# Moving part of the routing stage's work into the scan stage, with the scan's decay in SBUF and half of the rows parked in HBM

## The chip, the cores and the metric

The kernel is written in Bass for one core of a Trainium2 chip: the engines PE (TensorE), DVE (VectorE), ACT (ScalarE), POOL (GpSimd) and SP (SyncE), each with its own instruction queue, and 16 DMA engines. The metric is the device time of one execution in microseconds (us); the median of several runs counts, and lower is better.

## The reference

One layer on `x` of 8 batches x 1024 rows x 256 columns, fp32: a selective state-space scan as the first half and a mixture of experts with a shared expert as the second, each behind a layer norm and added to `x`.

```python
x = x + attn(layernorm(x))
x = x + ffn(layernorm(x))

# attn: for every batch, D = 256 channels, N = 8 states
dt = soft_clamp(softplus(x @ W_dt.T + b_dt), 0.001, 0.1, 0.5)
for t in range(L):
    dA = exp(soft_clamp(dt[t] * A, -8, 8, 0.5))      # tanh inside
    h = h * dA + (dt[t] * x[t]) * B[t]
    if t % 10 == 0:
        h = h * min(20 / norm(h), 1)
    y[t] = sum_n(h * C[t]) + D_param * x[t]

# ffn: 15 experts, the best 3 of each row; and one shared expert for all rows
scores = softmax(x @ gate_w.T)                       # best three, renormalised
y = sum of weight_e * fc2_e(gelu(g_e) * h_e * mult_e)
ys = s_fc2(gelu(gs) * xs * s_mult)                   # hs = x @ s_fc1.T + b, split in xs and gs
```

## The kernel before

Rows are worked in 16 groups of 512 (four tiles of 128), two groups to a batch. The stages follow each other with a barrier between them.

The load stage (0 to 149 us) normalises each group, turns it so that channels lie on partitions, projects it to dt, B and C, and stores the skip rows `x_skip` and the rows of B and C (`bc_rows`) to HBM. The turned rows and dt of all eight batches stay on chip in two arenas of SBUF, `arena_x` and `arena_dt`. DVE's `times_d` (L300), POOL's `rstds` (from L243), `add_skip` (L256) and `add_log` (L263) belong to it.

The scan stage (149 to 604 us) runs 64 units, one for each batch and state. In a unit ACT makes the decay in two steps, tanh (L513) and exp (L519); the exp is written into four banks of PSUM. POOL multiplies dt * x with the broadcast row of B into a ring of three `state` buffers in two halves (L591), and adds squares for the norm check (L579). DVE scans both halves of the channels (L670) with the decay as one input and the state buffer as the other:

```python
h = state[j % STATES][:, k, :]
dve.tensor_tensor_scan(h, decay(k), h, 0.0, ALU.mult, ALU.add).then_inc(scanned, 1)
```

PE turns the states back in eight pieces (L615); DVE multiplies five of them by C and adds them (`add_y`, L680), ACT scales the other three (`scale_y`, L528) and PE sums these in PSUM. SP loads one row of B for each unit (`load_b`, three buffers), the skip rows, and stores the finished rows to `x_mid`. Once per batch POOL multiplies x by dt (L572). If a norm had passed its bound, a slower path would run instead; with these inputs it doesn't.

The routing stage (604 to 1101 us) reads `x_mid` again, normalises it (L1348), stores it as `x_norm` for the experts, turns it (L1239), forms the logits (L1248), finds the three best and ranks the rows, and runs the shared expert: its first product in 64 slots `q`, four for each group (`fc1`, L1281 and L1286), gelu on ACT (L1362), the gated product on DVE (L1505), the second product (`fc2`, L1295), whose result DVE adds to the rows (L1517). Where each row goes is written as one-hot matrices by DVE (`hots`, L1487 and L1491), multiplied by row numbers on POOL (L1225) and placed by PE (`place`, L1271). The order of all this on each engine is written out by slots of `q`. The experts' weights w1 and w2 are loaded in pieces meanwhile; DVE scales w2 (L1523). Last in the stage are short tables on DVE.

The expert stage (1101 to 1758 us) gathers rows of `x_norm`, runs 208 tiles through the experts and adds their results. The change doesn't touch it.

Of the kernel before, what the change touches and what calls it, by code (L numbers as in the profile page):

```python
# [14 lines left out]
P = 128  # L15
# [17 lines left out]
def model_kernel(nc, x, W_dt_t, b_dt, W_bc_t, A_log, D_param, gate_t, fc1_t, fc1_b, mult_t, fc2_t,  # L33
# [26 lines left out]

    bc_rows = nc.dram_tensor("bc_rows", (2 * N, TOK), F32, kind="Internal").ap()
    choice_out = nc.dram_tensor("choice_out", (TOK * SLOTS + XT * P, D), F32, kind="Internal").ap()

    with ExitStack() as ctx:
# [73 lines left out]
        GN = GT * P  # L138
        with ExitStack() as part:
# [9 lines left out]
            weights_part = ExitStack()  # L149

            def sb(name, shape, dt=F32):
                return weights_part.enter_context(nc.sbuf_tensor(name, shape, dt))

            wdt = sb("wdt", [P, KD, D])
            wbc = sb("wbc", [P, KD, 2 * N])
            dbc = sb("dbc", [P, D])
            bdt = sb("bdt", [P, KD])
            one_col = sb("one_col", [P, 1])
            load_part = ExitStack()

            def sb(name, shape, dt=F32):
                return load_part.enter_context(nc.sbuf_tensor(name, shape, dt))

            CH = GT * P
            xin = [sb(f"xin{c}", [P, GT, D]) for c in range(4)]
            xn = [sb(f"xn{s}", [P, GT, D]) for s in range(2)]
            dx = [sb(f"dx{s}", [P, GT, D]) for s in range(2)]
            stats = [sb(f"stats{s}", [P, GT, 6]) for s in range(2)]
            meanvar = [sb(f"meanvar{s}", [P, GT, 2]) for s in range(2)]
            rstd = [sb(f"rstd{s}", [P, GT]) for s in range(2)]  # L170
            minus_mean = [sb(f"minus_mean{s}", [P, GT]) for s in range(2)]
            off = [sb(f"off{s}", [P, GT]) for s in range(2)]
            mag = [sb(f"mag{s}", [P, KD, CH]) for s in range(2)]
            bc = [sb(f"bc{c}", [2 * N, CH]) for c in range(4)]
            bc_kept, bc_sent = sem("bc_kept"), sems("bc_sent", 4)
            mean_turned, off_made = sem("mean_turned"), sem("off_made")

            c_loaded = sem("c_loaded")
            c_made = sem("c_made")
            c_a = sem("c_a")  # L180
            x_loaded, skip_stored = sems("x_loaded", 4), sems("skip_stored", 4)
            projected, mag_made, e_made, l_made, pos_made, sp_made, c_turned, c_kept = [sem(n) for n in (
                "projected", "mag_made", "e_made", "l_made", "pos_made", "sp_made", "c_turned", "c_kept")]
            (stats_made, aggregated, eps_added, rstd_made, xn_made, xn_turned, xT_written, dx_made,
             skip_made) = [sem(n) for n in (
                 "stats_made", "aggregated", "eps_added", "rstd_made", "xn_made", "xn_turned", "xT_written", "dx_made",
                 "skip_made")]

            with nc.Block() as block:
                @block.sync  # L190
                def _(sp):
                    sp.dma_start(wdt[:], W_dt_t.rearrange("(k p) e -> p k e", p=P)).then_inc(c_loaded, 16)
                    sp.dma_start(wbc[:], W_bc_t.rearrange("(k p) n -> p k n", p=P)).then_inc(c_loaded, 16)
                    sp.dma_start(dbc[:], D_param.partition_broadcast(P)).then_inc(c_loaded, 16)
                    with nc.allow_non_contiguous_dma(reason="small constants, once"):
                        sp.dma_start(bdt[:], b_dt.rearrange("(k p) -> p k", p=P)).then_inc(c_loaded, 16)
                    sp.dma_start(a_neg[:], A_log.rearrange("(k p) n -> p k n", p=P)).then_inc(c_loaded, 16)

                    def load(g, c):
                        sp.dma_start(xin[c][:], group_rows(x_rows, g)).then_inc(x_loaded[c], 16)  # L200

                    for c in range(4):
                        load(c, c)

                    def store_bc(j, c):
                        sp.wait_ge(bc_kept, j + 1)
                        sp.dma_start(bc_rows[:, ds(j * CH, CH)], bc[c][:]).then_inc(bc_sent[c], 16)

                    def step(it, c, g):
                        if not isinstance(g, int) or g > 3:  # L210
                            store_bc(g - 4, c)
                        sp.wait_ge(skip_made, g + 1)
                        sp.dma_start(group_rows(x_skip, g), xin[c][:]).then_inc(skip_stored[c], 16)
                        sp.wait_ge(skip_stored[c], (g - c) * 4 + 16)
                        if not isinstance(g, int) or g + 4 < GROUPS:
                            load(g + 4, c)
                    for g in range(GROUPS):
                        step(g // 4, g % 4, g)
                    for j in range(GROUPS - 4, GROUPS):
                        store_bc(j, j % 4)  # L220
                    for c in range(4):
                        sp.wait_ge(bc_sent[c], 4 * GROUPS)

                @block.gpsimd
                def _(pool):
                    pool.memset(ident[:], 0.0).then_inc(c_made, 1)
                    pool.memset(ones[:], 1.0).then_inc(c_made, 1)
                    pool.memset(minus_half[:], -0.5).then_inc(c_made, 1)
                    pool.memset(half[:], 0.5).then_inc(c_made, 1)
                    pool.memset(tanh_bias[:], -DT_MID * SHARP / (DT_HALF + 1e-8)).then_inc(c_made, 1)  # L230
                    pool.memset(one_col[:], 1.0).then_inc(c_made, 1)
                    pool.memset(dt_mid[:], DT_MID).then_inc(c_made, 1)
                    pool.iota(iota_i[:], pattern=[[1, E]], base=0, channel_multiplier=0).then_inc(c_made, 1)
                    pool.wait_ge(c_made, 8)
                    pool.affine_select(out=ident[:], in_=ident[:], compare_op=ALU.not_equal, fill=1.0,
                                       base=0, pattern=[[-1, P]], channel_multiplier=1).then_inc(c_made, 1)
                    pool.tensor_copy(expert_no[:], iota_i[:]).then_inc(c_made, 1)

                    def rstds(g, s):
                        pool.wait_ge(aggregated, g + 1)  # L240
                        wait(pool, xn_made, g - 1)
                        settle(pool)
                        pool.tensor_scalar(rstd[s][:], meanvar[s][:, :, 1], EPS, None, ALU.add).then_inc(eps_added, 1)  # L243
                        pool.wait_ge(eps_added, g + 1)
                        pool.tensor_scalar(minus_mean[s][:], meanvar[s][:, :, 0], -1.0, None, ALU.mult)\
                            .then_inc(mean_turned, 1)
                        pool.tensor_tensor(rstd[s][:], rstd[s][:], minus_half[:].to_broadcast([P, GT]), ALU.pow)\
                            .then_inc(rstd_made, 1)
                        pool.wait_ge(mean_turned, g + 1)
                        pool.wait_ge(rstd_made, g + 1)  # L250
                        pool.tensor_tensor(off[s][:], minus_mean[s][:], rstd[s][:], ALU.mult).then_inc(off_made, 1)

                    def add_skip(g, c):

                        pool.wait_ge(dx_made, g + 1)
                        pool.tensor_tensor(xin[c][:], xin[c][:], dx[c % 2][:], ALU.add).then_inc(skip_made, 1)  # L256

                    def add_log(j, s):
                        pool.wait_ge(pos_made, j + 1)
                        pool.wait_ge(l_made, j + 1)  # L260
                        settle(pool)
                        dt_j = dtT[:, :, ds(j * CH, CH)]
                        pool.tensor_tensor(dt_j, dt_j, mag[s][:], ALU.add).then_inc(sp_made, 1)  # L263

                    rstds(0, 0)

                    def step(it, c, g):
                        if g + 1 < GROUPS:
                            rstds(g + 1, (g + 1) % 2)
                        if g > 0:  # L270
                            add_skip(g - 1, (c - 1) % 4)
                        if g > 2:
                            add_log(g - 3, 1 - c % 2)
                    for g in range(GROUPS):
                        step(g // 4, g % 4, g)
# [6 lines left out]
                def _(dve):  # L282
# [40 lines left out]
                    def step(it, c, g):  # L323
                        s = c % 2
                        if g > 3:
                            keep_c(g - 4)
# [1599 lines left out]
```

## Time and profile before

| | us |
|---|---|
| median of 3 runs | 1761.89 |
| lowest and highest run | 1759.91, 1762.81 |
| the profiled execution | 1759.98 |
| its span, first to last instruction | 1758.4 |

The rows further down come from one profiled execution. A row for a group of instructions gives line, engine, operation, what is written and what is read (buffer numbers left out), shapes, and how often; then busy us in all, the mean in ns, and the engine's idle time just before them with what ended it. L12 is line 12 of the kernel before. Spans on POOL are rough, and ends of matmuls are modelled.

### The profile page before, as it was taken

How to read it: one execution, taken by the hardware profiler on the slowest of the kernel's cores; microseconds unless marked ns; L12 is line 12 of the kernel's file. 1: busy time of each engine (PE TensorE's matmuls, PEld its weight loads, DVE VectorE, ACT ScalarE, POOL GpSimd, SP SyncE). 2: the span in 40 equal slices, each digit the busy share in tenths (PEclk: the TensorE clock that was granted, in tenths of full speed). 3: DMA queues.
4: the chain of work that ended last, by engine and by line, in shares of the span. 5: the costliest groups of instructions: out<-in, count | busy, mean ns of one | idle time of the engine just before them, and what ended most of it. 6: DMA issues, size and time to landing. Idle time of an engine off the chain costs nothing. (4 is left out here: it accounts for less than half of the span.)

```text
span 1758.4 us, 25217 instructions
## 1 busy us (share of the span) xinstructions
PE 1504.8 (86%) x6120; PEld 953.5 (54%) x6120; DVE 1150.1 (65%) x2349; ACT 855.0 (49%) x1467; POOL 991.3 (56%) x835
## 2 busy tenths in 40 slices
PE   6893677776766569999999998899999999999995
PEld 3342444544544346666666666466666666666663
DVE  5664999999999654646465556345666666666665
ACT  6887989899898521221121211333434333333332
POOL 6896887888788332212121110566666666666662
PEclk9996888889799879999999999899999999999998
DMA  3333233233333154442121131323444545445454
GB/s 141 137 113 134 85 120 122 107 98 129 121 120 108 60 170 151 151 139 73 66 78 60 49 127 64 123 88 135 160 165 154 172 148 176 149 154 170 153 170 145
DMA packets 74193, 219.11 MB, mean 125 GB/s; under 512 B 14544, under 2 KB 15568, under 8 KB 73936
## 3 DMA queue, kind: packets, MB, share of 16 engines
q1 hardware_dynamic: 49840, 145.29, 24.5%
q0 software_dynamic: 19968, 54.55, 9.0%
q10 hardware_dynamic: 4256, 17.71, 3.0%
q8 instruction: 60, 0.98, 0.2%
q14 instruction: 69, 0.57, 0.1%
HBM read 147.78 MB, written 69.73 MB: 124 GB/s over the span
## 5 line engine op out<-in xcount | busy, mean ns | idle before, releaser
L1753 PE MATMUL bank<-arena_dt,xgT 128*128 x832 | 393.7, 596 | 0.1
L591 POOL TENSOR_TENSOR state<-arena_x,b_all 128x1024 f32<-128x1024 f32 x128 | 301.6, 2367 | 66.9 <-issue 64.4
L615 PE MATMUL bank<-ident,state 128*128 128x128 f32 x1024 | 202.3, 332 | 148.4 <-ACT scaled L528 71.2
L1718 POOL DMA_INDIRECT choice_out<-ye,ids x208 | 205.7, 989 | 163.7 <-DVE ye L1853 160.4
L670 DVE TENSOR_TENSOR_SCAN state<-bank,state 128x1024 f32<-128x1024 f32 x128 | 291.5, 2278 | 5.0 <-POOL state L591 4.9
L1225 POOL TENSOR_TENSOR b<-b,choice_no 128x768 f32<-128x768 f32 x32 | 68.1, 2127 | 349.8 <-DVE b L1487 349.8
L615 PEld LDWEIGHTS bank<-ident,state 128*128 128x128 f32 x1024 | 157.2, 211 | 199.4 <-DVE state L670 112.4
L1839 DVE TENSOR_TENSOR hid<-bank,arena_x 128x512 f32<-128x512 f32 x208 | 143.8, 691 | 183.3 <-PE bank L1753 183.3
L1709 POOL DMA_INDIRECT xg<-x_norm,tokens x208 | 202.3, 973 | 70.6 <-issue 60.9
L1819 ACT ACTIVATE gluT<-bank 128x256 f32<-128x256 f32 x208 | 79.7, 383 | 321.8 <-PE bank L1762 314.1
L1770 PE MATMUL bank<-arena_x,gluT 128*128 x832 | 213.9, 380 | 0.0
L1753 PEld LDWEIGHTS bank<-arena_dt,xgT 128*128 128x128 f32 x832 | 142.7, 191 | 100.7 <-issue 100.6
L1362 ACT ACTIVATE sgel<-bank,sb 128x512 f32<-128x512 f32 x64 | 44.0, 687 | 285.3 <-PE bank L1281 279.8
L519 ACT ACTIVATE bank<-tanh_z 128x1024 f32<-128x1024 f32 x128 | 131.7, 1029 | 39.3 <-DVE state L670 37.6
L680 DVE SCALAR_TENSOR_TENSOR y_acc<-bank,c_tok,y_acc 128x256 f32<-128x256 f32 x320 | 134.4, 469 | 23.7 <-PE bank L615 23.4
L1770 PEld LDWEIGHTS bank<-arena_x,gluT 128*128 128x128 f32 x832 | 141.9, 190 | 10.7
L1853 DVE TENSOR_TENSOR ye<-bank,b 128x256 f32<-128x256 f32 x208 | 88.3, 424 | 84.0 <-PE bank L1770 83.3
L513 ACT ACTIVATE tanh_z<-arena_dt,a_neg 128x1024 f32<-128x1024 f32 x128 | 139.4, 1138 | 0.1
L1281 PE MATMUL bank<-xnT,sw 128*128 128x512 f32 x256 | 124.4, 609 | 6.3 <-issue 6.3
L1286 PE MATMUL bank<-xnT,sw 128*128 128x512 f32 x256 | 120.8, 594 | 0.7 <-DVE sglu L1505 0.7
L1762 PEld LDWEIGHTS bank<-ident,glu 128*128 128x128 f32 x416 | 58.4, 141 | 110.6 <-issue 106.1
L1505 DVE SCALAR_TENSOR_TENSOR sglu<-bank,sb,sgel 128x512 f32<-128x512 f32 x64 | 47.7, 745 | 104.6 <-PE bank L1286 104.6
(197 smaller groups left out, 2356.4 us busy)
## 6 DMA issues: line engine op xcount, KB each, us to landing
b_all<-bc_rows SPq DMA_DIRECT2D x64, 512.0 KB, 3.7
y_in<-choice_out SPq DMA_DIRECT2D x32, 768.0 KB, 5.0
xin<-in_x SPq DMA_DIRECT2D x16, 512.0 KB, 3.5
x_skip<-xin SPq DMA_DIRECT2D x16, 512.0 KB, 2.6
y_acc<-x_skip SPq DMA_DIRECT2D x8, 1024.0 KB, 6.7
x_mid<-y_acc SPq DMA_DIRECT2D x8, 1024.0 KB, 6.5
arena_x<-x_mid SPq DMA_DIRECT2D x16, 512.0 KB, 4.4
xm<-x_mid SPq DMA_DIRECT2D x16, 512.0 KB, 3.3
```

What stands on the lines that cost most here:

```text
L513: last = act.activation(tanh_z[:, k, :], dtT4[:, k, b, :], ACT.Tanh, scale=a_neg[:, k, n:n + 1])
L519: act.activation(decay(k), tanh_z[:, k, :], ACT.Exp, scale=DA_HALF / SHARP).then_inc(decay_made, 1)
L591: pool.tensor_tensor(state[j % STATES][:, :, here], gT[:, :, b, here], b_all[j % BUFS][:, here].unsqueeze(1).to_broadcast([P, KD, TH]), AL ...
L615: last = pe.transpose(bank[:, TURN + (BY_PE * j + q) % 2, i * D + k * P:i * D + (k + 1) * P], state[j % STATES][:, k, t // GT * CH + t % G ...
L670: dve.tensor_tensor_scan(h, decay(k), h, 0.0, ALU.mult, ALU.add).then_inc(scanned, 1)
L680: last = dve.scalar_tensor_tensor(y_acc[b % 2][:, t, :], bank[:, TURN + (BY_PE * j + q) % 2, i * D:(i + 1) * D], c_tok[:, b * TB + t, n:n ...
L1281: last = pe.matmul(bank[:, 2 * (q % 2), :], sw1[:, k, FS + i * P:FS + (i + 1) * P], xT_j[:, k, :], start=(k == 0), stop=(k == KD - 1))
L1709: pool.indirect_dma_start(out=xg[c][:], out_offset=None, in_=x_norm, in_offset=bass.IndirectOffsetOnAxis(ap=tokens[:, j:j + 1], axis=0))\
L1718: pool.indirect_dma_start(out=choice_out, out_offset=bass.IndirectOffsetOnAxis(ap=ids[:, j:j + 1], axis=0), in_=ye[c][:], in_offset=None). ...
L1753: last = pe.matmul(bank[:, 2 + s, :], xgT[s][:, k, :], w1[:, k, ds(e_no * (2 * F), 2 * F)], start=(k == 0), stop=(k == KD - 1))
L1770: last = pe.matmul(bank[:, 6 + s, 0:D], gluT[s][:, k, :], w2[:, k, ds(e_no * D, D)], start=(k == 0), stop=(k == F // P - 1))
L1839: dve.tensor_tensor(hid[s][:], bank[:, 2 + s, :], b1[:, ds(e_no * (2 * F), 2 * F)], ALU.add).then_inc(hid_made, 1)
```

## The change

The scan stage takes over, for groups 0 to 12 (`EARLY` = 13), the second layer norm, the turn, the logits and the first product of the shared expert. These run in units 10 to 63, a quarter of a group in each unit. The two halves of the first product, one with its bias, are written to a new tensor in HBM, `hid_rows`, and the routing stage loads them from there in a ring of four buffers. The normalised rows are stored to `x_norm` from the scan stage. Groups 13 to 15 are done in the routing stage as before, one slot of their first product in each of twelve groups' turns.

To make room, only four batches (`KEEP` = 4) lie on chip at a time: the load stage takes batches 4 to 7 first and parks them in HBM, and the scan stage loads each back when an earlier batch is done. The decay moves from PSUM into two buffers `z` in the arena, in place over the tanh, and the four banks that it had hold the first product, the logits and the turned rows. `y_acc` has three buffers.

The routing stage's order is rewritten: one round for each group. DVE does half of the gated products, POOL the other half, and POOL also adds the second bias to the rows and scales w2 and the shared expert's second weight, which DVE did. The slower path is given the same new outputs.

```diff
+                        def park(j):
+                            sp.wait_ge(xT_written, j + 1)
+                            sp.wait_ge(sp_made, j + 1)
+                            wait(sp, parked[j % 2], 32 * (j // 2))
+                            at = kept_at(j)
+                            sp.dma_start(x_parked[:, :, at], xs[:, :, at]).then_inc(parked[j % 2], 16)
+                            sp.dma_start(dt_parked[:, :, at], dts[:, :, at]).then_inc(parked[j % 2], 16)
...
+            z = [in_arena(arena_x, free_x, KD * T).rearrange("p (k t) -> p k t", k=KD) for _ in range(2)]
...
                     def exps(j, k):
-                        act.wait_ge(tanh_made, j + 1)
-                        wait(act, scanned, 2 * (j - 1) + k + 1)
-                        act.activation(decay(k), tanh_z[:, k, :], ACT.Exp, scale=DA_HALF / SHARP).then_inc(decay_made, 1)
+                        act.wait_ge(tanh_made, 2 * j + k + 1)
+                        act.activation(z[j % 2][:, k, :], z[j % 2][:, k, :], ACT.Exp, scale=DA_HALF / SHARP)\
+                           .then_inc(decay_made, 1)
...
-                        dve.tensor_tensor_scan(h, decay(k), h, 0.0, ALU.mult, ALU.add).then_inc(scanned, 1)
+                        dve.tensor_tensor_scan(h, z[j % 2][:, k, :], h, 0.0, ALU.mult, ALU.add).then_inc(scanned, 1)
...
+                    def fc1(q, h, done, kept):
+                        g, i = q // KS, q % KS
+                        pe.wait_ge(xnT_made, g + 1)
+                        wait(pe, kept, q)
+                        for k in range(KD):
+                            last = pe.matmul(bank[:, (GATE, XS)[h], :], sw1[:, k, (FS, 0)[h] + i * P:(FS, 0)[h] + (i + 1) * P],
+                                             xnT[g % 2][:, k, :], start=(k == 0), stop=(k == KD - 1))
+                        last.then_inc(done, 1)
...
+                        for q in slot_at(j):
+                            fc1(q, 0, gate_done, gate_kept)
                         turn(j, 2)
                         turn(j, 3)
+                        for q in slot_at(j):
+                            fc1(q, 1, x_done, x_kept)
                         turn(j, 4)
+                        for q in slot_at(j):
+                            if q % KS < 2:
+                                logits(q // KS, 2 * (q % KS))
+                        for g in group_at(j, TURNED):
+                            turn_xn2(g)
...
+                    def store_hid(q):
+                        sp.wait_ge(gate_kept, q + 1)
+                        sp.wait_ge(x_kept, q + 1)
+                        sp.dma_start(hid_rows[q], hid[q % HIDS]).then_inc(hid_stored[q % HIDS], 16)
...
+                    def load_hid(q):
+                        ring_free(sp, q)
+                        if q >= EARLY_SLOTS:
+                            e = q - EARLY_SLOTS
+                            sp.wait_ge(late_stored[e % 2], 16 * (e // 2 + 1))
+                        sp.dma_start(hid[q % HIDS], hid_rows[q]).then_inc(hid_loaded[q % HIDS], 16)
...
+                    for s in range(SLOTS_ALL):
+                        if s < GROUPS:
+                            glu(KS * s + 1)
+                            glu(KS * s + 3)
+                            add_bias(s)
+                        if 0 <= s - 2 < GROUPS:
+                            numbers(s - 2)
...
+                        if 0 <= s - 9 < 4:
+                            pool.wait_ge(w2_loaded, 16 * (1 + W2N))
+                            scale_w2(s - 9)
```

## Rows read from the trace of the kernel before

**Rows 1.** Windows of three stages; columns: busy us and instructions by engine, clock, DMA

```profile
149.00:604.00 455.00, 309.36 (x1312) 214.10 (x1312) 420.44 (x474) 398.89 (x529) 367.29 (x199) 0.86 0.32 109
604.00:633.20 29.20, 5.57 (x25) 5.12 (x25) 12.18 (x58) 4.38 (x6) 10.50 (x26) 0.55 0.70 242
633.20:1084.20 451.00, 435.50 (x1872) 286.01 (x1872) 243.17 (x758) 91.30 (x142) 90.78 (x83) 0.99 0.28 97
```

**Rows 2.** Single lines: duration ns min/median/max, first and last start us

```profile
L670 DVE TENSOR_TENSOR_SCAN state<-bank,state x128: 2265/2277/2291, 161.6 to 593.9; 128x1024 f32<-128x1024 f32 x128
...
L591 POOL TENSOR_TENSOR state<-arena_x,b_all x128: 2340/2368/2387, 156.8 to 583.4; 128x1024 f32<-128x1024 f32 x128
...
L300 DVE TENSOR_TENSOR dx<-xn,dbc x16: 1190/1352/3350, 15.2 to 127.0; 128x1024 f32<-128x1024 f32 x16
...
L243 POOL TENSOR_SCALAR rstd<-meanvar x16: 232/614/1167, 11.0 to 117.5; 128x4 f32<-128x4 f32 x16
```

**Rows 3.** Timeline, DVE and POOL, load stage and scan stage: start us, us

```profile
18.08 2.36 POOL L256 TENSOR_TENSOR xin<-xin,dx 128x1024 f32<-128x1024 f32 x1
18.17 3.35 DVE L300 TENSOR_TENSOR dx<-xn,dbc 128x1024 f32<-128x1024 f32 x1
20.52 1.09 POOL L243 TENSOR_SCALAR rstd<-meanvar 128x4 f32<-128x4 f32 x1
...
175.92 2.36 POOL L591 TENSOR_TENSOR state<-arena_x,b_all 128x1024 f32<-128x1024 f32 x1
176.60 2.28 DVE L670 TENSOR_TENSOR_SCAN state<-bank,state 128x1024 f32<-128x1024 f32 x1
```

**Rows 4.** Groups by line, scan stage

```profile
L591 POOL TENSOR_TENSOR state<-arena_x,b_all 128x1024 f32<-128x1024 f32 x128 | 301.6, 2367 | 66.9 <-issue 64.4 <-DVE arena_x L664 1.2 <-POOL arena_x L572 1.2
L670 DVE TENSOR_TENSOR_SCAN state<-bank,state 128x1024 f32<-128x1024 f32 x128 | 291.5, 2278 | 5.0 <-POOL state L591 4.9
...
L680 DVE SCALAR_TENSOR_TENSOR y_acc<-bank,c_tok,y_acc 128x256 f32<-128x256 f32 x320 | 134.4, 469 | 23.7 <-PE bank L615 23.4
L519 ACT ACTIVATE bank<-tanh_z 128x1024 f32<-128x1024 f32 x128 | 131.7, 1029 | 39.3 <-DVE state L670 37.6
...
L572 POOL TENSOR_TENSOR arena_x<-arena_x,arena_dt 128x1024 f32<-128x1024 f32 x15 | 35.5, 2366 | 6.5 <-ACT arena_dt L504 6.4
L579 POOL TENSOR_TENSOR state_sq<-state_sq,sq_one 128x206 f32<-128x206 f32 x56 | 35.0, 624 | 9.9 <-ACT sq_one L543 9.9
```

**Rows 5.** Timeline, PE in the routing stage: start us, us

```profile
815.25 1.85 PE L1248 MATMUL bank<-gate,xnT 128*128 128x15 f32 x16
...
820.47 1.88 PE L1281 MATMUL bank<-xnT,sw 128*128 128x512 f32 x4
...
822.19 1.88 PE L1286 MATMUL bank<-xnT,sw 128*128 128x512 f32 x4
...
824.58 1.54 PE L1271 MATMUL bank<-b 128*120 128x128 f32 x12 [0.51 <-POOL b L1225]
...
829.39 3.62 PE L1295 MATMUL bank<-sw,sglu 128*128 128x256 f32 x16
...
834.28 1.04 PE L1239 MATMUL bank<-ident,arena_x 128*128 128x128 f32 x8
```

**Rows 6.** DMA issues: count, KB each, median us from issue to landing

```profile
b_all<-bc_rows SPq DMA_DIRECT2D x64, 512.0 KB, 3.7
...
xm<-x_mid SPq DMA_DIRECT2D x16, 512.0 KB, 3.3
```

**Rows 7.** Groups by line, routing stage, and one of the expert stage (L1847)

```profile
L1847 DVE TENSOR_TENSOR glu<-hid,act_g 128x256 f32<-128x256 f32 x208 | 86.3, 415 | 1.1 <-ACT act_g L1807 1.0
...
L1225 POOL TENSOR_TENSOR b<-b,choice_no 128x768 f32<-128x768 f32 x32 | 68.1, 2127 | 349.8 <-DVE b L1487 349.8
...
L1487 DVE TENSOR_TENSOR b<-b,slot_block 128x768 f32<-128x768 f32 x32 | 30.4, 949 | 0.0
...
L1491 DVE TENSOR_TENSOR b<-b,column 128x720 f32<-128x720 f32 x32 | 28.8, 901 | 0.0
```

More of the change, by code:

```diff
@@ L597, in _ @@
                             times_dt(b + 1, n - 6)
+                        for g in group_at(j, ROOTED):
+                            rstds(g)
                     add_square(UNITS - 2)
@@ new lines, in add_bias, with glu @@
+                    def add_bias(j):
+                        pool.wait_ge(xm_loaded[j % 2], 16 * (j // 2 + 1))
+                        pool.tensor_tensor(xm[j % 2][:], xm[j % 2][:], sb2[:].unsqueeze(1).to_broadcast([P, GT, D]), ALU.add)\
+                            .then_inc(bias_in, 1)
+                    def glu(q):
+                        j, i = q // KS, q % KS
+                        pool.wait_ge(gelu_made, q + 1)
+                        wait(pool, o_done, 2 * (j - 1))
+                        pool.tensor_tensor(sglu[j % 2][:, i, :], hid[q % HIDS][:, 0, :], hid[q % HIDS][:, 1, :], ALU.mult)\
+                            .then_inc(glu_on_pool, 1)
@@ new lines, in fc1 @@
+                    def fc1(e):
+                        n, i = e // KS, e % KS
+                        pe.wait_ge(xnT_made, n + 1)
+                        for h, bank_no, done, kept in ((FS, 0, gate_done, gate_kept), (0, 1, x_done, x_kept)):
+                            wait(pe, kept, e)
+                            for k in range(KD):
+                                last = pe.matmul(bank[:, bank_no, :], sw1[:, k, h + i * P:h + (i + 1) * P],
+                                                 xnT[:, k, :], start=(k == 0), stop=(k == KD - 1))
+                            last.then_inc(done, 1)
@@ new lines, in _ @@
+                    for s in range(SLOTS_ALL):
+                        for n in late_at(s, 1):
+                            turn(n)
+                        for e in fc1_at(s):
+                            fc1(e)
+                        if s == GROUPS + 2:
+                            spread_blocks()
+                        if 0 <= s - 3 < GROUPS:
+                            place(s - 3, 0)
+                            place(s - 3, 1)
+                        if 0 <= s - 1 < GROUPS:
+                            fc2(s - 1, 0)
+                        if s < GROUPS:
+                            rank(s)
+                        if 0 <= s - 1 < GROUPS:
+                            fc2(s - 1, 1)
+                        for n in late_at(s, 2):
+                            logits(n)
```

1347 lines of the change are left out of this document (826 added, 521 removed).

## The prediction, made before the changed kernel ran

> **What bounds the kernel now.** I read the stages first, as windows [rows 1], then the groups by line of the stages that the change touches, then single instructions in the timeline. The scan stage (149 to 604 us) is DVE's: busy 420.4 of 455 us, ACT 398.9, POOL 367.3, PE only 309.4. One of its 64 units (one batch, one state) takes (596.2 - 161.6) / 63.6 = 6.83 us, from the first scan's start to the end of the last [rows 2]. The routing stage (633.2 to 1084.2 us) is PE's: busy 435.5 of 451 us, DVE 243.2, POOL 90.8. So the change moves PE work out of a stage that waits for PE into one where PE has 146 us to spare. That side of it is sound. The question is what the move does to DVE and POOL in the scan stage.
>
> The second thing to see is how DVE and POOL share SBUF. In the load stage POOL's L256 ran from 18.08 to 20.44; DVE's L300, a product of two SBUF tiles, was issued at 18.17 and ended at 21.52, after 3.35 us, where its shortest run took 1.19 [rows 2, 3]. It ended 1.08 us after POOL did: it had waited for the whole POOL instruction. POOL's next operation (L243, 0.23 us when free) then ended at 21.61, 0.09 after DVE's end: it waited too, and DVE, which had come first, went first. In the scan stage nothing of that is seen. At 175.92 and 176.60 a POOL product and a DVE scan lie over each other [rows 3], and over 128 scans the duration is 2265 to 2291 ns [rows 2]. The difference is the scan's operand: the decay lies in PSUM (`bank`), only the state in SBUF.
>
> **The change part by part.**
>
> *Decay in SBUF.* ACT's exponential now writes `z` in the arena, and the scan reads `z` and the state, both in SBUF, as L300 reads its two. The trace has no large scan of that form. Below: it waits for nobody, as its PSUM form does, and costs 0. Above: each scan and each POOL instruction that reads SBUF exclude each other. I take the upper end, because the nearest row by operands is L300, and what L300 and the present scan differ in is just the operand that is moved. Then the scan stage is a queue at one lock: scans 291.5 us, POOL's products 301.6, its 15 products with dt 35.5, its sums of squares 35.0 [rows 4], together 663.6. A handover saves 0.11 (1.19 - 1.08) on DVE's side and 0.14 (0.23 - 0.09) on POOL's, once for each of 128 scans: 32 us, leaving 632. DVE's other work (additions, copies out of PSUM) fits under POOL's holds: a unit has five additions of 0.47 [rows 4] and one new copy of about 0.7, 3.1 us, against POOL's 5.8 (372.1 / 64). For POOL's small layer norm operations of 13 groups (0.2 to 1 us each) and for moments when the lock lies idle I add 18: 650. What lies outside the rotation stays (455 minus 439.4, from 156.8, the first product, to 596.2): 16. The stage takes 666 us, **+211**. Ends, if the lock holds: 632 + 16 = 648 (+193), and 664 + 22 + 20 + 16 = 722 (+267).
> The Trainium skill (SBUF — State Buffer, section "Who interferes with whom") says that a DVE instruction with two SBUF inputs contends with a GpSimd instruction that reads SBUF, the loser blocking for the whole instruction; on L300 the trace agrees, 3.35 us for 1.19. By that rule the stage is the 666 us above, and by the scan's present row alone it would be the lock-free 555 below.
>
> *Work added to the scan stage.* 52 slots of the first shared product: eight matmuls of 128x512, issued every 0.43 us, two groups of four from 820.47 to 822.19 and on, so 3.44 us a slot, 179 us; 13 times the logits, 1.85 us, 24; 13 turns, 1.04, 14 [rows 5]: **217 us of PE**. PE then has 309.4 + 217 = 526 us, below 666, so under the lock it is hidden; without the lock it is the floor. ACT gets 52 copies of 512 columns, 13 of 1024 and 52 normalising operations of 256. None is wider than L519's 1024, 1.03 us [rows 4], so at most 120 us on top of 398.9: under 526, hidden. DVE's added 60 us or so stay under POOL's holds.
>
> *SP's queue.* The stores of products and rows and the batch loads wait for ACT and DVE. Behind them on SP lie the loads of `b_all`, 3.7 us to landing [rows 6]. POOL needs them two units later, 13 us at 6.83 a unit: hidden. If a store waited longer than about 9 us, POOL's products would come late next.
>
> *Load stage.* 16 more stores of 512 KB, and on SP a wait for POOL's `add_log` of a group, which POOL does before the `add_skip` for which SP waits anyway. The buffers' next use is four groups away. I take +3 (0 to +8).
>
> *Routing stage.* It loses the 217 us of PE, so PE's floor is 435.5 - 217 = 218 us. But add_bias, half of the gated products and the scaling of w2 go to POOL, which shares SBUF with DVE there too. The lock's sum for 16 groups is made of DVE's comparisons 30.4 + 28.8; POOL's L1225 68.1; add_bias on POOL 16 x 2.37 (1024 columns, as L591) = 38; 32 gated products on DVE at 0.68 (between 0.415 for 256 columns and 0.949 for 768) = 22, and 32 on POOL at 1.18 (half of 2.37) = 38; w2 on POOL, 7680 columns at 2.31 ns, 18 [rows 4, 7]: 243 us, 15.2 a group. PE, DVE and POOL hand the same group round in fixed order, so I take 17 a group, 272, and 18 for the three slots in which the last groups drain after the loop (two second products of 3.62 and three pairs of placings of 1.54 [rows 5] make 16.5 of it): 290 in place of 451, **-161**. Ends: 243 + 10 (-198), and 20 a group with 25 of drain (-106). The wait for the stage's first loads (29 us [rows 1]) stays: fewer x rows come first, but POOL's constants and sw2 lie ahead of its first gated product.
>
> *Sum:* 1759.98 + 211 + 3 - 161 = **1813 us**. The median of the runs shown, 1761.89, lies 1.9 above the profiled execution, which itself has 1.6 outside its span: no correction.
>
> **The rivals.**
>
> A, forecast: the lock holds, 10.2 us a unit (650 / 64).
>
> B, no lock: the scan reads its second SBUF operand without excluding POOL. For it: no row shows a scan waiting. Against: L300. Then PE is the bound with 526 us; in fixed order it loses some of its time to scale_y and add_y as now, so 555 (526 to 600): +100. 1760 + 100 + 3 - 161 = 1702, faster. The point from which it decides: the kernel is not slower if the scan stage grows by under 158 us, that is under 9.3 us a unit.
>
> C, both stages at their floors: scan 648, routing 253: 1760 + 193 + 3 - 198 = 1758, no change. Against it: PE in the routing stage reached 97% only because nothing else there was near its limit, and now lock and PE both are.
>
> D, the routing stage becomes DMA's. It moved 97 GB/s over 451 us [rows 1], 43.7 MB; 64 loads of 0.52 MB and 12 late stores come, 26 transfers of rows go: 70 MB in 290 us is 241 GB/s. The stretch before it moved 242 GB/s at a busy share of 0.70 [rows 1], so 345 is all there is. A slot with a piece of w1 moves 5.6 MB, 16.3 us: just under 17. If loads stretch from 3.3 us [rows 6] so that four buffers don't cover them, 20 us a slot: 1760 + 211 + 3 - 106 = 1868.
>
> **How the numbers follow.** A 0.72, B 0.15, C 0.07, D 0.06. Less than 0.2% (3.5 us) is about what a measurement of this kernel can't tell from no change. A's own range is 1765 to 1875, from its ends taken one at a time: 1760 + 193 + 3 - 161 = 1795 and 1760 + 211 + 3 - 198 = 1776, a little lower for both in part; 1760 + 267 + 3 - 161 = 1869. B goes to 1702, at its floor of 526 to 1673. The range 1695 to 1880 holds A, D, C and more than half of B. Faster: B and half of C, 0.18; same 0.02; slower 0.80.
>
> **What would show it.** Right: the scan's mean rises from 2.28 to 4 us or more, POOL's product from 2.37 as well, their busy shares in the scan stage near full while their durations sum to more than the stage, and scans that end 2.2 us after a POOL product does; the stage is 640 to 720 us; PE is not busy more than 85% there. The routing loop takes 16 to 18 us a group, DVE's comparisons and POOL's products show stretched durations, and the wait of PE for POOL grows. Wrong: scans still at 2.27 us with a unit near 8.7 us (B); a routing loop above 19 us a group with late loads of `hid` (D); a granted clock at the lower of its two levels, 1.2 GHz, through the scan stage, which would make PE's 526 us longer and PE the bound.

## The result and the profile after

The changed kernel takes 1820.62 us (median of four runs, 1817.71 to 1823.57); the kernel before, on the same chip, 1761.95. The ratio is 1.0335, 95% interval 1.0314 to 1.0355: slower by 3.4%. The forecast was 1813. In the experiments further down the kernel before, run beside them, took 1759.0 to 1759.7 us, so two or three us between a run there and the changed kernel are no difference.

First the windows, cut near the events of [rows 1] (start, scan stage, wait for the routing stage, routing loop); columns as there:

```profile
0.00:150.80 150.80, 113.81 (x384) 51.96 (x384) 83.93 (x193) 113.77 (x167) 114.13 (x111) 0.98 0.48 174
150.80:815.60 664.80, 506.31 (x2035) 320.07 (x2036) 559.62 (x639) 457.64 (x645) 611.67 (x251) 0.88 0.41 139
815.60:851.30 35.70, 0.93 (x7) 0.71 (x5) 8.92 (x35) 5.91 (x9) 11.46 (x21) 0.57 0.64 213
851.30:1147.60 296.30, 240.44 (x1168) 193.44 (x1168) 233.86 (x615) 65.24 (x98) 157.66 (x90) 0.89 0.67 238
```

Set against [rows 1], the load stage ends 1.8 us later (150.8 against 149), the scan stage takes 664.8 in place of 455 (+209.8), the wait 35.7 for 29.2 (+6.5), and the routing loop 296.3 for 451 (-154.7). What follows takes 674.2 us in both kernels. The sum is +63.4, the whole difference of the two spans (1821.8 and 1758.4). The marks between the scan stage, the wait and the loop are not quite the same events: 815.6 lies 2.4 us before the store of the last rows of x (817.96), where 604 lies just behind its own (603.88). Counted to that store the scan stage grew by 212.3 us, and the wait and the loop together lost 150.7. POOL, busy for 81% of the scan stage before, is now busy for 92% of it, PE for only 76%.

Why POOL is busy, the groups by line of the scan stage show; they answer to [rows 4] (scan, POOL's product, sums of squares, products with dt), and two of the small layer norm operations stand below:

```profile
L713 POOL TENSOR_TENSOR state<-arena_x,b_all 128x1024 f32<-128x1024 f32 x128 | 411.6, 3233 | 31.2 <-issue 25.9 <-PE bank L739 3.7 <-DVE arena_x L825 1.2
L831 DVE TENSOR_TENSOR_SCAN state<-arena_x,state 128x1024 f32<-128x1024 f32 x128 | 372.6, 2912 | 39.7 <-POOL state L713 39.7
...
L688 POOL TENSOR_TENSOR state_sq<-state_sq,sq_one 128x206 f32<-128x206 f32 x56 | 82.4, 1472 | 6.9 <-ACT sq_one L621 6.9
L681 POOL TENSOR_TENSOR arena_x<-arena_x,arena_dt 128x1024 f32<-128x1024 f32 x15 | 49.5, 3302 | 4.5 <-ACT arena_dt L582 4.5
...
L701 POOL TENSOR_TENSOR off<-minus_mean,rstd 128x4 f32<-128x4 f32 x13 | 29.4, 2264 | 1.9
L694 POOL TENSOR_SCALAR rstd<-meanvar 128x4 f32<-128x4 f32 x13 | 27.3, 2098 | 1.1
```

The same instructions on the same shapes have become longer: the scan from 2278 to 2912 ns, POOL's product from 2367 to 3233, the sum of squares from 624 to 1472. An operation on four columns takes 2.1 us, where one of that shape took 0.23 at its shortest [rows 2]. A profile counts as busy what an engine waits inside an instruction, so such growth is waiting. The five POOL groups shown and the scans sum to 972.8 us in a stage of 664.8.

How one waits for the other, the timeline of DVE and POOL near the end of the stage shows (start us, us):

```profile
791.33 6.69 POOL L713 TENSOR_TENSOR state<-arena_x,b_all 128x1024 f32<-128x1024 f32 x2
791.91 3.95 DVE L831 TENSOR_TENSOR_SCAN state<-arena_x,state 128x1024 f32<-128x1024 f32 x1
795.78 1.63 DVE L841 SCALAR_TENSOR_TENSOR y_acc<-bank,c_tok,y_acc 128x256 f32<-128x256 f32 x4
797.33 2.83 DVE L831 TENSOR_TENSOR_SCAN state<-arena_x,state 128x1024 f32<-128x1024 f32 x1
797.97 2.61 POOL L688 TENSOR_TENSOR state_sq<-state_sq,sq_one 128x206 f32<-128x206 f32 x1
```

If POOL's first product took its free 2.36 us, it ended at 793.69; the scan, issued at 791.91, ended at 795.86, 2.17 later. The second product ended at 798.02, 2.16 after the scan. The next scan ended at 800.16, 2.14 after that, and the sum of squares 0.42 after the scan. It is one queue: product, scan, product, scan, square. Not every product waits:

```profile
L713 POOL TENSOR_TENSOR state<-arena_x,b_all x128: 2331/2392/4373, 158.5 to 793.7; 128x1024 f32<-128x1024 f32 x128
```

The median (2392 ns) is close to the free duration, and 57 of the 128 took over 3.6 us; the mean of 3233 lies between the two kinds. The additions at 795.78, which read one operand from PSUM (`bank`) and one from SBUF, run 1.63 us for four inside POOL's hold, undisturbed.

### The profile page after: what moved, and what is told of

It is laid out like the page before. It is cut to its first block and busy times, and to the rows that moved or that the text cites. A ratio compares the mean times of both kernels' runs of the same rounds, so it can differ in the third digit from the quotient of the medians.

```text
span 1821.8 us, 25551 instructions
## 1 busy us (share of the span) xinstructions
PE 1501.2 (82%) x6120; PEld 962.4 (53%) x6120; DVE 1277.6 (70%) x2347; ACT 889.4 (49%) x1543; POOL 1303.2 (72%) x889
## 5 line engine op out<-in xcount | busy, mean ns | idle before, releaser
L713 POOL TENSOR_TENSOR state<-arena_x,b_all 128x1024 f32<-128x1024 f32 x128 | 411.6, 3233 | 31.2 <-issue 25.9
L831 DVE TENSOR_TENSOR_SCAN state<-arena_x,state 128x1024 f32<-128x1024 f32 x128 | 372.6, 2912 | 39.7 <-POOL state L713 39.7
L739 PE MATMUL bank<-ident,state 128*128 128x128 f32 x1024 | 196.3, 324 | 164.7 <-DVE y_acc L841 58.9
L768 PE MATMUL bank<-arena_x,arena_dt 128*128 128x512 f32 x416 | 201.8, 609 | 0.0
L591 ACT ACTIVATE arena_x<-arena_dt,a_neg 128x1024 f32<-128x1024 f32 x128 | 139.9, 1147 | 0.0
L596 ACT ACTIVATE arena_x<-arena_x 128x1024 f32<-128x1024 f32 x128 | 135.3, 1058 | 0.0
L606 ACT ACTIVATE scaled<-bank,c_tok 128x256 f32<-128x256 f32 x192 | 76.7, 471 | 119.6 <-PE bank L739 119.5
L841 DVE SCALAR_TENSOR_TENSOR y_acc<-bank,c_tok,y_acc 128x256 f32<-128x256 f32 x240 | 100.6, 466 | 44.2 <-PE bank L739 43.9
L1741 PE MATMUL bank<-sw,sglu 128*128 128x256 f32 x512 | 118.6, 386 | 0.0
L2237 ACT ACTIVATE act_g<-hid 128x256 f32<-128x256 f32 x208 | 86.6, 417 | 53.6 <-DVE hid L2269 53.6
L768 PEld LDWEIGHTS bank<-arena_x,arena_dt 128*128 128x128 f32 x416 | 77.6, 198 | 55.1 <-issue 52.8
```

Of the source, the lines that this page charges most:

```text
L591: act.activation(z[j % 2][:, k, :], dtT4[:, k, b % KEEP, :], ACT.Tanh, scale=a_neg[:, k, n:n + 1]).then_inc(tanh_made, 1)
L596: act.activation(z[j % 2][:, k, :], z[j % 2][:, k, :], ACT.Exp, scale=DA_HALF / SHARP)\
L713: pool.tensor_tensor(state[j % STATES][:, :, here], gT4[:, :, b % KEEP, here], b_all[j % BUFS][:, here].unsqueeze(1).to_broadcast([P, KD, ...
L739: last = pe.transpose(bank[:, TURN + (BY_PE * j + q) % 2, i * D + k * P:i * D + (k + 1) * P], state[j % STATES][:, k, t // GT * CH + t % G ...
L768: last = pe.matmul(bank[:, (GATE, XS)[h], :], sw1[:, k, (FS, 0)[h] + i * P:(FS, 0)[h] + (i + 1) * P], xnT[g % 2][:, k, :], start=(k == 0), ...
L831: dve.tensor_tensor_scan(h, z[j % 2][:, k, :], h, 0.0, ALU.mult, ALU.add).then_inc(scanned, 1)
```

## Experiments

Two theories of the 210 us in the scan stage. **Theory 1**: a scan with two SBUF operands and a POOL instruction that reads SBUF exclude each other. **Theory 2**: the moved PE work, with the copies and waits it brings, lengthens the stage, and the operand is harmless. "Rotation" below is the time from the start of the first scan to the end of the last (start of the last as the row gives it, plus 2.3): 434.6 us before [rows 2], 644.2 in the changed kernel (163.2 to 807.4).

**The operand alone.** A control first: the kernel before, with ACT's order changed so that one buffer in SBUF would do.

```
-    tanhs(j + 1)             # tanh of both halves
-    exps(j + 1, 0)
+    decays(j + 1, 0)         # tanh, then exponential, of one half
...
-    exps(j + 1, 1)
+    decays(j + 1, 1)
```

> Control for the next run: the kernel before, decay still in PSUM, but ACT makes tanh and exponential of each half one behind the other and only once the scan of the same half of the unit before has ended. Both theories: the same as before, 1755 to 1780 us, scans at 2.27 us, since a unit of 6.83 us leaves ACT 4.5 us between two scans of one half for 2.2 us of work.

Measured: 1762.58 us, ratio to before 1.0019 (1.0008 to 1.0031), rotation 437.8. Then one line of it changed:

```
 def decay(k):
-    return bank[:, 2 * k:2 * k + 2, :].rearrange("p b t -> p (b t)")
+    return tanh_z[:, k, :]
```

> The control with one line changed: the exponential is written into SBUF (in place) in place of PSUM and the scan reads it there. No work is moved, nothing is parked. Theory 1 (a scan with two SBUF operands and a POOL instruction that reads SBUF exclude each other): the lock's sum without the small layer norm operations is 632 us, so the scan stage takes about 648 us (620 to 700) in place of 455, the mean scan rises to at least 2.8 us and POOL's product to at least 3, and the time is about 1955 us (1925 to 2000). Theory 2 (the moved PE work and its waits lengthen the stage, the operand is harmless): within 20 us of the control.

Measured: 1937.99 us, ratio 1.1019 (1.1001 to 1.1038), 175.4 us over the control, with not one instruction of PE added. The rotation is 613 us: 160.0 to 770.7, plus 2.3. Time, scan and product lie where the first theory put them. Its scan row, then its two main groups, then POOL and DVE in the timeline:

```profile
L664 DVE TENSOR_TENSOR_SCAN state<-tanh_z,state x128: 2275/2840/4391, 160.0 to 770.7; 128x1024 f32<-128x1024 f32 x128
```

```profile
L585 POOL TENSOR_TENSOR state<-arena_x,b_all 128x1024 f32<-128x1024 f32 x128 | 504.8, 3967 | 2.4 <-DVE arena_x L658 1.2 <-POOL arena_x L566 1.2
...
L664 DVE TENSOR_TENSOR_SCAN state<-tanh_z,state 128x1024 f32<-128x1024 f32 x128 | 364.8, 2851 | 128.8 <-POOL state L585 73.0 <-ACT tanh_z L515 55.7
```

```profile
506.19 2.29 DVE L664 TENSOR_TENSOR_SCAN state<-tanh_z,state 128x1024 f32<-128x1024 f32 x1 [2.25 <-ACT tanh_z L515]
506.28 8.69 POOL L585 TENSOR_TENSOR state<-arena_x,b_all 128x1024 f32<-128x1024 f32 x2
508.40 1.63 DVE L674 SCALAR_TENSOR_TENSOR y_acc<-bank,c_tok,y_acc 128x256 f32<-128x256 f32 x4
509.95 2.85 DVE L664 TENSOR_TENSOR_SCAN state<-tanh_z,state 128x1024 f32<-128x1024 f32 x1
```

Two products take 8.69 us, where 4.73 would be free: each waits out one scan. POOL never rests (608.35 of 613 us busy), so ACT's waits for its one buffer do not bound a unit, which takes 9.6 us (613 / 63.6). Theory 2 is gone as the main cause. PE, which here merely waits, also got a lower clock: 0.67 of full speed over the rotation where the control had 0.86. First the control's rotation, then this run's:

```profile
160.00:598.00 438.00, 306.03 (x1285) 210.87 (x1285) 414.78 (x464) 397.04 (x519) 360.63 (x195) 0.86 0.31 105
160.00:773.00 613.00, 380.50 (x1284) 249.81 (x1284) 488.66 (x463) 402.26 (x518) 608.35 (x195) 0.67 0.23 75
```

**The lock away, the moved work kept.**

```
-    pool.tensor_tensor(state[...][:, :, here], gT4[...], b_all[...], ALU.mult)
+    pool.memset(state[j % STATES][:, :, here], 1e-4)
```

> The changed kernel, but POOL fills each half of the state with a constant where it formed the product of x dt and B, so that its large instructions read no SBUF (the states are not the reference's, all else runs as it did). Theory 1: the scans fall back to 2.27 us, PE becomes the bound, a unit takes 8.2 to 9.0 us, the scan stage 545 to 600 us in place of 665, and the time is 1700 to 1755 us; this is the price that the prediction gave to its rival without a lock (555 us, 1702). Theory 2: the stage stays at 640 us or more and the time at 1795 or more.

Measured: 1700.0 us, ratio 0.966 (0.9644 to 0.9676), rotation 526 us. The scan row and the rotation as a window:

```profile
L829 DVE TENSOR_TENSOR_SCAN state<-arena_x,state x128: 2257/2281/4386, 158.4 to 682.1; 128x1024 f32<-128x1024 f32 x128
```

```profile
158.40:684.40 526.00, 457.45 (x2003) 292.87 (x2004) 493.26 (x629) 441.72 (x634) 307.30 (x247) 0.97 0.49 169
```

The median scan is free again with both operands in SBUF, while POOL goes on writing SBUF beside it: 53 of the 128 fills lie over a scan for 0.3 us or more, and every fill takes 0.95 us. The mean scan is 2448 ns, the longest 4386, since POOL's sums of squares, its products with dt and its layer norm operations still read SBUF here. So it is POOL's reading that the scan excludes. The Trainium skill (SBUF — State Buffer, section "Who interferes with whom") says just this: a DVE instruction with two SBUF inputs contends with a GpSimd (POOL) instruction that reads SBUF, not with one that only writes it. POOL has less to do here as well (fills of 0.95 us), so the run shows what the stage costs without POOL's reads, not without the lock alone; but POOL's free work, 301.6 + 35.5 + 35.0 us [rows 4], would have fitted into 526.

**Less PE work, the lock kept.**

```
-    for k in range(KD):      # fc1 of the scan stage
+    for k in range(1):
```

> The changed kernel, but the early part of the first shared product multiplies only one of the two blocks of 128 rows (the shared expert's output is then not the reference's): 208 matmuls of 0.61 us fewer, some 100 us of PE's work out of the scan stage. Theory 1: PE was not what the stage waited for, it shrinks by less than 25 us, the time is 1795 us or more. Theory 2: the stage loses 60 to 100 us, the time is 1720 to 1760 us.

Measured: 1817.88 us, 2.7 below the changed kernel, rotation 640.8 in place of 644.2, as the first theory expected. The rotation of the changed kernel and, below it, of this run:

```profile
163.20:807.40 644.20, 498.30 (x2003) 315.12 (x2004) 552.63 (x629) 443.33 (x630) 603.97 (x247) 0.88 0.41 136
164.30:805.10 640.80, 443.00 (x1801) 293.49 (x1801) 551.08 (x630) 443.71 (x631) 608.97 (x247) 0.81 0.41 137
```

PE's instructions fell by 202 of 2003 (as far as recorded), but its busy time only by 55 us (498.3 to 443.0), while its clock fell from 0.88 to 0.81. Either way the stage did not care. PE was not its bound.

**Half of the decays back in PSUM.** The turned rows now share the two banks of the first product, the logits lie in one of these, and the first scan of each unit reads its decay from the two banks freed.

```
+    def decay(j, k):
+        if k == 0:
+            return bank[:, DECAY:DECAY + 2, :].rearrange("p b t -> p (b t)")
+        return z[j % 2][:, k, :]
```

> A version that should beat both: the changed kernel with the decay of one of the two half-scans of each unit back in PSUM. Two PSUM banks come free for it by letting the turned rows share the two banks of the first product, with the logits in one of them. Theory 1: of two scans a unit only one takes the lock: 2.28 + 4.71 + 0.55 + 0.55 - 0.25 + about 0.3 for small operations = 8.1 us a unit, a little under PE's 8.2, so 8.7 to 9.3 with what fixed order costs; the stage takes 575 to 610 us and the time is 1730 to 1765 us. The scan that reads PSUM runs at 2.27 us, the other above 2.8. Theory 2: no faster than the changed kernel, since PE's order is stricter here.

Measured: 1759.34 us, ratio to before 0.9991 (0.9982 to 1.0001), 61 us below the changed kernel, rotation 580 us, 9.1 a unit. That lies within the first theory's range, but it only equals the kernel before, which it was to beat. Groups by line, shapes apart:

```profile
L842 DVE TENSOR_TENSOR_SCAN state<-arena_x,state 128x1024 f32<-128x1024 f32 x64 | 186.6, 2916 | 0.0
L842 DVE TENSOR_TENSOR_SCAN state<-bank,state 128x1024 f32<-128x1024 f32 x64 | 145.5, 2274 | 8.7 <-POOL state L720 8.7
L695 POOL TENSOR_TENSOR state_sq<-state_sq,sq_one 128x206 f32<-128x206 f32 x56 | 45.0, 804 | 12.9 <-ACT sq_one L628 12.9
```

In one kernel, the scan that reads PSUM takes 2274 ns and the one that reads SBUF 2916. This is the cleanest pair of the study, and the next run turns the halves round: there too the long scan is the one with both operands in SBUF.

Which half it is matters. ACT waited 38.7 us (290 to 700 us) for the first scan to free the PSUM buffer, so the other half was tried, with PE's turn of the normalised rows one step later, and ACT's copy of them moved behind it.

> The version with half of the decays in PSUM, but the other half of them: the second scan of a unit reads PSUM, so ACT's wait for the buffer (38.7 us from 290 to 700 us) falls together with the wait of the sum of squares that follows it anyway; and the turn of the normalised rows stands one step later on PE, where DVE's copy that it waits for (22.8 us) has been done. If these waits, and no longer the lock, keep that version from PE's floor of 526 us: the rotation falls from 580 us to 545 to 568, the time to 1725 to 1750 us. If the lock still sets it: 575 us or more, 1755 or more.

Measured: 1794.79 us, ratio 1.0198 (1.0182 to 1.0213), rotation 618 us. The expectation failed in size and in sign against the version above.

```profile
L842 DVE TENSOR_TENSOR_SCAN state<-arena_x,state 128x1024 f32<-128x1024 f32 x64 | 197.4, 3085 | 5.9 <-POOL state L720 5.8
L842 DVE TENSOR_TENSOR_SCAN state<-bank,state 128x1024 f32<-128x1024 f32 x64 | 145.6, 2275 | 0.0
...
L695 POOL TENSOR_TENSOR state_sq<-state_sq,sq_one 128x206 f32<-128x206 f32 x56 | 114.4, 2043 | 9.5 <-ACT sq_one L628 9.5
```

POOL's sum of squares follows the second scan and now meets the next unit's first scan, in SBUF: 2043 ns for 804, 69 us more on POOL. ACT's wait for PE's turned states (30.3 us in the version above) grew to 90.7. Which of the edits brought which part of the 35 us was not taken apart.

**The routing stage.** Three runs ask what holds it at 17.1 us a group: the gated products of DVE start at 852.9 us in the first group and at 1115.7 in the last, (1115.7 - 852.9) / 15.4, since the last start is the second such product of the last group, about 15.4 groups after the first.

```
-    if 1 <= s <= W2N: ...            # a piece of w2, then of w1, a group
-    if W2N < s < W2N + W1N: ...
+    if s == GROUPS - 1: ...          # all pieces here
...
-    if 0 <= s - 9 < 4: scale_w2(s - 9)
+    if 0 <= s - 15 < 4: scale_w2(s - 15)
```

> The changed kernel, but the experts' weights (w2 in four pieces, w1 in seven) are loaded after the routing stage's last group in place of one piece a group, and POOL's scaling of w2 moves behind the groups with them. If the loop's 17.1 us a group are the lock's and the handing round's: 16.3 us or more a group up to the last group. If the transfers that collide with the loads of the first products (130.9 us of ACT's waits) set a part of it: 15.6 us a group or less. The whole time is longer or equal either way, since the weights now come at the end (about 10 MB, some 30 us).

Measured: one run, 1814.08 us; 16.0 a group (848.5 to 1094.2). Between the two limits, so neither side is shown. The time, expected to be no shorter, came out 6.5 us below the changed kernel, which one run doesn't establish. Nor is it a clean cut: POOL's scaling of w2, 13.5 us of SBUF reads, left the loop with the loads. Loads of the first products landed after 4.9 us for 5.4.

```
-    pool.tensor_tensor(xm[...], xm[...], sb2[...], ALU.add).then_inc(bias_in, 1)
+    pool.sem_inc(bias_in, 1)
```

> The changed kernel, but POOL leaves out the addition of the second bias in the routing stage (16 instructions of 1024 columns; the shared expert's output lacks that bias). If the lock between DVE and POOL sets the routing loop: 1.5 to 2.6 us a group less, 24 to 42 us in all, about 1787 us. If transfers or the handing round set it: less than 8 us.

Measured: 1803.47 us, 17 below the changed kernel (expected 24 to 42 by the lock, under 8 otherwise); 16.0 us a group. DVE's groups in the routing stage, first the changed kernel, then this run:

```profile
L1942 DVE TENSOR_TENSOR b<-b,column 128x720 f32<-128x720 f32 x32 | 43.8, 1369 | 0.0
...
L1908 DVE TENSOR_TENSOR seen<-seen,arena_x 128x15 f32<-128x15 f32 x64 | 25.3, 396 | 2.2
```

```profile
L1941 DVE TENSOR_TENSOR b<-b,column 128x720 f32<-128x720 f32 x32 | 28.8, 899 | 0.0
...
L1907 DVE TENSOR_TENSOR seen<-seen,arena_x 128x15 f32<-128x15 f32 x64 | 16.1, 251 | 2.2
```

The comparison is back at the 901 ns of [rows 7]. So DVE's waiting inside its instructions is part of the loop, by a lock that is not a matter of the scan. But leaving out 41 us of POOL gained only 17. The loops, from the first to the last gated product on DVE, of the changed kernel and of this run:

```profile
852.90:1115.70 262.80, 214.75 (x1023) 170.77 (x1024) 211.32 (x580) 62.70 (x95) 144.46 (x84) 0.89 0.71 249
848.10:1094.40 246.30, 207.77 (x1021) 164.45 (x1022) 179.76 (x581) 62.50 (x95) 104.00 (x69) 0.93 0.76 266
```

DVE's busy time fell by 31.6 us and the loop by 16.5. Of the rest, DVE's waits for PE's second product took a part: they rose from 27.6 to 42.7. The loads and stores are the same in both runs, and here they moved at 266 GB/s where the changed kernel moved 249. So 249 GB/s was not all that the transfers can do, and their rate did not set the loop.

```
-    xm = [sb(f"xm{c}", [P, GT, D]) for c in range(2)]
+    xm = [sb(f"xm{c}", [P, GT, D]) for c in range(3)]
...
-    load_xm(s); load_hid of the next group
+    load_hid of the next group; load_xm(s + 1)
```

The last two lines tell SP's order in words. Two small tables move into the arena, to make room for the third buffer.

> The changed kernel with only SP's queue in the routing stage reordered: x rows go through three buffers in place of two, so that the load of a group's rows no longer waits for the store issued just before it, and the four loads of the next group's first products stand ahead of it. Theory Q (a part of the 17.1 us a group is SP's queue: loads of first products issued late behind that wait, 60.6 us in 14 waits): ACT's wait for those loads falls from 130.9 us to under 90, the loop loses 0.8 to 1.8 us a group, the time is 1792 to 1808 us. Theory L (the lock between DVE and POOL alone, 15.2 us a group plus the handing round): less than 6 us gained, 1815 or more.

Measured: 1822.69 us, no gain; ACT still waits 129.0 us for the first products. The expectation failed: SP's wait for the store (60.6 us before) is gone from its list, and its waits for DVE's gated products rose from 78.5 to 145.3 instead. So the loads are late mostly because DVE frees their buffers late, and not because of the order on SP. What ACT's 130.9 us cost isn't shown by this run, since they stayed. In the changed kernel DVE waits only 4.0 us of the loop for ACT's gelu; POOL waits 58.9 us for it. Both versions together (the second half in PSUM, this queue):

> Both together: the other half of the decays in PSUM and the reordered queue. The parts don't meet, so their gains add: by the two expectations above about 1722 us (1700 to 1745), faster than the kernel before by 1 to 3.5%.

Measured: 1798.81 us, ratio 1.021 (1.019 to 1.023), as the second half alone.

Last, two attempts to take POOL's reads out of the routing stage, on top of the first version:

```
+    pe.matmul(at, ones[0:1, :], sb2[0:1, :], start=True, stop=False)   # in fc2; add_bias leaves POOL
```

> The first version (the first half-scan's decay in PSUM), and in the routing stage the second bias is added by PE as one more step of the second product (a row of ones by the bias, 64 matmuls of 128x256) in place of POOL's 16 additions of 1024 columns. If the lock between DVE and POOL sets that loop, as leaving the bias out gained 17 us: 1759 - 17 + 0 to 8 (64 x 0.39 = 25 us more on PE, busy 240 of 296 us there) = 1742 to 1750 us, faster than the kernel before. If PE is the bound once POOL is relieved: 1755 us or more.

Measured: 1773.0 us, ratio 1.0072 (1.006 to 1.0084).

```
+    dve.tensor_scalar(slot_hot[h][:, m, :], number[:, 0:P], slot_block[...], choice_no[...], ALU.is_equal, ALU.mult)
```

> The same, and POOL's 32 products of 768 columns in the routing stage (61.6 us there, of which part is waiting) go as well: DVE compares and multiplies at once, in 12 operations of 128 columns a group with two scalars a row in place of 2 of 768 columns. DVE's own work stays about the same (12 x 0.2 = 2.4 us for 2 x 1.2), the lock loses another 3.8 us of POOL a group. If the lock sets the loop: another 8 to 25 us less than the version with the bias on PE, 1718 to 1742 us. If not: the same within 5 us, or slower by DVE's fixed cost of an instruction.

Measured: 1771.57 us, ratio 1.0074 (1.0061 to 1.0087). Both gains failed to come, and both times lie where the other side of the expectation put them (1755 or more, and the same within 5 us). The window from 783 to 1050 us, within the loop, of the first version and, below it, of the one with the bias on PE:

```profile
783.00:1050.00 267.00, 214.12 (x1029) 170.00 (x1030) 208.51 (x584) 64.40 (x99) 148.93 (x87) 0.90 0.71 247
```

```profile
783.00:1050.00 267.00, 246.93 (x1106) 172.81 (x1106) 176.47 (x559) 64.49 (x98) 108.89 (x70) 0.95 0.70 242
```

DVE fell from 208.5 to 176.5 us as the lock would have it, and PE rose from 214 to 247 of 267: PE is the bound again, and DVE's waits for its second product (790 to 1050 us) rose from 28.7 to 76.6. The price was mis-sized: 64 products of the bias are 128 instructions in the trace, 45.5 us busy, not 25.

```profile
L1743 PE MATMUL bank<-sb,ones 1*128 1x256 f32 x128 | 45.5, 435 | 0.0
```

With PE at 92%, taking POOL's 32 products away changes nothing.

No version that gives the reference's result beat the kernel before by more than a measurement can tell; the first one equals it.

## Why the prediction was right

*Lock in the scan stage*: right. The forecast of 650 us counts from POOL's first product, not from the first scan; counted so, the changed kernel took 648.9 (158.5 to 807.4). The stage grew by 212.3, to the store of the last rows of x, where +211 stood in the sum. That the two agree so closely is partly luck, since two parts were off in opposite directions. The queue at the lock was put at 632 without the small operations; with the operand alone it measures 617.8 (155.2 to 773.0), 14 less. For POOL's layer norm operations and idle moments 18 was added; the changed kernel takes 31 more than the run with the operand alone, 13 over that, of which the halved product gives back 3.4. The two kernels also differ in buffers and in ACT's order, so the 31 is not the price of the moved work alone.

*The handing over*: the prediction expected scans of 4 us or more. They average 2.91. This was the wrong reading of who waits: POOL issues its second product the moment the first ends, so nearly half of its products wait for most of a scan (57 of 128 took over 3.6 us), while DVE, held up by its additions, mostly comes when a product is well on its way and waits a fraction. Another sign failed as well: in the routing loop PE's wait for POOL, 12.4 us before, didn't grow but went. PE waited 43.7 us for a copy of DVE's instead. The 2.2 us between the end of a product and the end of the scan came as forecast (2.17, 2.14).

*PE's 217 us hidden*: right, by the halved product (-2.7 us). *Rival B*, no lock: its price was 1702, and the run without POOL's reads gives 1700.0. That is close in part by luck: counted between the same stores, that run's scan stage grew by 91 us where B has 100, and its wait and routing loop lost 150 where B has 161. The rival did not happen.

*Load stage*: +3 forecast, +1.8 measured. *SP's queue and the wait of the routing stage*: the 29 us wait was to stay; by the windows it took 6.5 more. Of these, 2.5 belong to the scan stage, by where the marks lie. SP's queue between the stages, first of the kernel before, then of the changed one:

```profile
603.88 0.39 SPq L728 DMA_DIRECT2D x_mid<-y_acc  x1
609.92 2.85 SPq L1137 DMA_DIRECT2D arena_x<-x_mid  x4
...
809.01 7.38 SPq L951 DMA_DIRECT2D hid_rows<-arena_dt  x2
817.96 0.39 SPq L929 DMA_DIRECT2D x_mid<-y_acc  x1
827.43 1.64 SPq L1550 DMA_DIRECT2D hidr<-hid_rows  x3
```

From the store of x rows to the first load of the next stage 9.5 us pass, where before 6.0 passed. That is 3.4 of the 4.0 us that are left; why the next stage starts later behind its store was not traced.

*Routing stage*: 290 forecast, 296.3 measured; 17 us a group, 17.1 measured. Sixteen groups make 273 of the 296, so the drain was the mis-sized term: 23 us are left for it, 18 were forecast. The reason, the lock plus the handing round of a group, is borne out by half: without the bias the lock's part shrinks and the loop with it, but by 17 us for 41 of POOL. *Rival D*, the loop bound by transfers: not by their rate, since the same transfers ran at 266 GB/s without the bias. Loads land after 5.4 us in place of the 3.3 assumed, and ACT waits for them; that this costs nothing isn't shown. That the weights' transfers cost up to 1.1 us a group can't be excluded, since POOL's scaling moved with them.

The error that is left is 7.6 us of 1820.6. The forecast had 1.2 too much in the load stage, 1.3 too little in the scan stage and 10.3 too little in the wait and the routing loop, and the runs' median lies 3 below the profiled execution.

## What to carry to other kernels

Before an operand of a DVE instruction is moved from PSUM to SBUF, count what POOL reads from SBUF in the same stage: if DVE then reads two SBUF operands, the two engines' durations add up instead of overlapping, as they did here. The sign of the lock is a duration that grew at the same shape, on both engines; add up the free durations to estimate the new time (here 632 us with the handovers taken off, for 617.8 measured). What stands right behind a locked instruction matters as well: a 0.62 us operation of POOL costs 2.0 when it meets a scan.

## What was not expected of the hardware

TensorE's clock answers to a wait elsewhere. With the decay alone moved, PE's work was the same, but spread over 613 us; the granted clock fell from 0.86 to 0.67 on average, a mix of the two levels, 1.2 and 2.4 GHz, and the transposes rose from 334 to 394 ns, first the control, then the decay in SBUF:

```profile
L609 PE MATMUL bank<-ident,state 128*128 128x128 f32 x1024 | 203.4, 334 | 149.3 <-ACT scaled L524 80.4 <-DVE y_acc L674 34.8 <-DVE state L664 29.6
L609 PE MATMUL bank<-ident,state 128*128 128x128 f32 x1024 | 246.7, 394 | 252.1 <-DVE y_acc L674 136.3 <-DVE state L664 62.3 <-ACT scaled L524 51.9
```

In the changed kernel's rotation, where PE is busy for 498 us of 644, the clock was 0.88. So PE's busy time is no fixed sum of its work. The changed kernel's scan stage has 506 us of it, less than the 309.4 + 217 = 526 of the forecast. The halved product took out half of a group of matmuls that had been busy for 201.8 us: the group fell to 122.0, at the clock of 0.81, and PE's busy time in the rotation by 55 only.
